# Eight-deep rings in the first expert layer, four banks for the last shared tiles, and an attention whose plain neighbour sum runs one tile ahead

## The chip, the cores and the metric

One core of a Trainium2 chip runs the whole program. The metric is the device time of one execution in microseconds (us). Engines are named as the profile names them: PE is the matrix engine (PEld its weight loads), DVE, ACT and POOL the vector, scalar and GpSimd engines, SP the engine that issues most DMAs.

## The reference

Two blocks, each a graph layer and a layer of experts, with residual additions, on 2048 nodes of 256 values in float32:

```python
x = x + gnn0(layernorm(x), adj)                 # masked sum over neighbours, divided by the row's sum
x = x + ffn0(layernorm(x)[None])[0]             # 64 experts, top 2, hidden size 128, and a shared expert
x = x + gnn1(layernorm(x), adj, adj)            # attention over neighbours
x = x + ffn1(layernorm(x)[None])[0]             # 8 experts, top 2, hidden size 256, layer norm on results
```

The two layers that the change touches, cut to the mathematics:

```python
# ffn0: each node goes to two of 64 experts; the shared expert takes every node
h = silu(einsum('ecd,edh->ech', buf, w1)) * einsum('ecd,edh->ech', buf, w3)
y = einsum('ech,ehd->ecd', h, w2)
routed = (y_pairs.reshape(-1, K, d) * top_scores[..., None]).sum(axis=1)
shared = silu(xf @ sw1) * (xf @ sw3) @ sw2
# gnn1
h = x @ W_sa
scores = (h @ a_sa[0, :256])[:, None] + (h @ a_sa[0, 256:])[None, :]
e = where(adj != 0, exp(-leaky_relu(scores, 0.01)), 0.0)
x_a = (e / (e.sum(1, keepdims=True) + 1e-5)) @ h      # the attention product
x_b = adj @ (x @ W_gcnb) + b_gcnb                     # the plain neighbour sum
attn_a = sigmoid(concatenate([adj @ x, x], 1) @ Wa.T + ba)   # attn_b with Wb, bb
out = sigmoid(attn_a * x_a + attn_b * x_b)
```

## The kernel before

The nodes are cut into 16 tiles of 128 (`NT`). Each engine has one list of instructions, written by hand; the engines meet through semaphores only, so the order of each list is the order of the code. `sweep` writes a function `..._step(t, c, i)` as straight code for the first and last values of `t` and as a loop between them (`i` counts the loop's turns); within a step, the work of several neighbouring `t` stands together.

The stages follow one another: first graph layer, routing, first experts, shared expert and combination, projection, attention, second routing, second experts, final addition.

**First experts** (64 of them, at most 96 rows each, in the usual case). For expert t:
- SP loads its rows into one of four places of `xio` (`load_x`, L342) and its weights into one of eight places (`load_w`, L321). Both are issued in `expert_loads0` (L350): the rows of t+4 once the transposes of expert t are done, the weights of t+8 once the last product of expert t is done. U is 4 and V is 8.
- PE transposes the rows (`tr_x`, L1492), multiplies them by w1 and w3 (`hidden0`, L1498) and the gated result by w2 (L1517). Its step holds the transposes of t+1, the hidden products of t and the last product of t-1. In every eighth step a tile of the shared expert is put in (`shared_hidden` L1432, `shared_down` L1446): tiles 6 to 11.
- ACT copies the transposed rows (L659) and takes tanh (L665); DVE gates (L1001, L1004) and copies the result into one of four other places of `xio` (`copy_y`, L1010), which waits until the result four experts before has left.
- POOL makes the places of the result rows from the last column of the loaded rows (`pair_index`, L497) and sends the results to memory (`scatter0`, L503).

**Shared tiles 12 to 15 and combination.** The hidden products alternate between PSUM banks 6 and 7, and each waits until DVE has gated the tile two before. DVE's loop over 16 tiles (`combine`, L1088, statistics L1118, a normalised row) has gate 15 and the additions 14 and 15 among its first turns. ACT takes the square root of each tile's variance (L712; its function needs a table load after the tanh functions), normalises, and copies the transposed tiles (L604) for the projection on PE (L1568, L1570).

**Attention** (`attention_step`, 16 tiles). For tile t, PE's `attend` makes the plain neighbour sum (L1597: 16 matmuls of `adj_buf` with `rowsQ` into bank 2 or 3) and then the attention product (L1353: 16 matmuls of `inc_buf` with `rowsP` into bank 0 or 1), then the transposes of the normalised row of tile t-2 (L1383) and the logits of t-3. DVE makes the weights e (L1227, L1229, L1236, with exponentials on ACT) and, in `finish_nodes` (L1240 on), the gates, the bias, the division and the sum; the output tanh follows on ACT (L740), and `normalise_row` (L1133) in a later step. `attend(t)` waits for `sums_ready` of tile t-2, since both of its banks are read there:

```python
            def attend(t, turn, half, reused):
                if reused:
                    pe.wait_ge(s["sums_ready"], t - 1)
                pe.wait_ge(adj_in[half], 16 * turn + 16)
```

## Time and profile before

| what | value |
|---|---|
| runs of the kernel, median of 3 (lowest to highest) | 788.82 us (787.68 to 790.5) |
| the profiled execution | 787.53 us |
| its span | 785.8 us |
| mean granted clock of PE in it | 0.951 |
| PE busy in the span | 665.9 us (85%) |
| DVE, ACT, POOL busy | 497.3, 321.5, 256.1 us |
| HBM traffic | read 88.74 MB, written 26.14 MB |

The difference between 787.53 and 785.8 lies around the span. Times in the trace count from the start of the span; a busy time is the time in which an engine executes, and the chain of waits is followed back from the last instruction to what released each step. The granted clock is given as a share of full speed.

### The profile page before, as it was taken

To read this page: it belongs to the slowest core of one execution; us is meant where nothing else is said; L and a number is where in the kernel's file an instruction comes from. 1 tells how busy PE (TensorE), PEld (TensorE's weight loads), DVE (VectorE), ACT (ScalarE), POOL (GpSimd) and SP (SyncE) were. 2 spreads that over 40 slices of the span, in tenths; PEclk is the share of its full clock that TensorE was granted. 3 is DMA by queue.
4 is the path that set the end of the run, shared out by engine and by line. 5 is a ranking of instruction groups with operands and counts; after the bars stand their busy time and mean duration, and the time that the engine had idled before them with its cause. 6 is when DMAs were issued, how large, how long until landed. Compare 5 with 4: busy or idle time off the path is not lost.

```text
span 785.8 us, 14518 instructions
## 1 busy us (share of the span) xinstructions
PE 665.9 (85%) x3939; PEld 567.6 (72%) x3940; DVE 497.3 (63%) x1341; ACT 321.5 (41%) x674; POOL 256.1 (33%) x349
## 2 busy tenths in 40 slices
PE   0999999998889998979898999999999517999840
PEld 0788888886767777868786888888888416777630
DVE  5688888864444444585588667767763482756547
ACT  5555665122222222258324334424433204766620
POOL 2007888853455544400000000000000005777740
PEclk9999999999999999989999999999999756999985
DMA  9996436014788888370711221311310302232328
GB/s 342 294 290 198 148 134 248 34 68 130 244 246 242 259 246 256 89 274 1 262 60 60 100 82 60 113 68 60 113 67 13 122 0 62 83 103 91 95 67 301
DMA packets 55637, 112.41 MB, mean 143 GB/s; under 512 B 8807, under 2 KB 35707, under 8 KB 51242
## 3 DMA queue, kind: packets, MB, share of 16 engines
q1 hardware_dynamic: 42986, 87.87, 34.5%
q0 software_dynamic: 8352, 17.73, 7.0%
q10 hardware_dynamic: 4256, 6.29, 2.3%
q8 instruction: 19, 0.31, 0.2%
q14 instruction: 24, 0.20, 0.1%
HBM read 88.74 MB, written 26.14 MB: 146 GB/s over the span
## 4 chain that ended last, share of the span: by engine, by line
PE 53%; DVE 15%; DMA 11%; issue 9%; POOL 5%; SPq 3%; ACT 2%; DVEq 1%; POOLq 0%; ACTq 0%
PE bank L1597 12%; PE bank L1353 11%; PE bank L1367 7%; DMA xio<-x_dram 7%; PE bank L1498 4%; PE banks L1432 2%; PE bank L1568 2%; PE bank L1570 2%; DMA adj_buf<-xn_dram,idx_t 2%; PE bank L1517 2%; PE bank L1492 2%; PE bank L1634 2%; POOL adj_buf L538 2%; DVE inc_buf L833 1%; DVE negs L1229 1%
## 5 line engine op out<-in xcount | busy, mean ns | idle before, releaser
L1597 PE MATMUL bank<-rowsQ,adj_buf 128*128 128x258 f32 x512 | 116.7, 386 | 0.0
L1353 PE MATMUL bank<-rowsP,inc_buf 128*128 128x257 f32 x512 | 113.8, 379 | 1.7 <-DVE inc_buf L1236 1.7
L1367 PE MATMUL bank<-rowsP,inc_buf 128*128 128x257 f32 x480 | 110.6, 382 | 0.0
L1353 PEld LDWEIGHTS bank<-rowsP,inc_buf 128*128 128x128 f32 x512 | 96.8, 189 | 16.4 <-DVE inc_buf L1236 2.1
L1597 PEld LDWEIGHTS bank<-rowsQ,adj_buf 128*128 128x128 f32 x512 | 96.8, 191 | 14.4
L554 POOL COPY idx_t<-tab 128x1 int32<-128x1 int32 x8 | 1.6, 196 | 323.6 <-DVEq L1223 323.6
L1367 PEld LDWEIGHTS bank<-rowsP,inc_buf 128*128 128x128 f32 x480 | 88.7, 190 | 11.6
L503 POOL DMA_INDIRECT pairs_dram<-xio,idx_t x64 | 60.5, 946 | 69.5 <-DVE xio L1010 54.9
L659 ACT ACTIVATE xT_t<-bank 128x192 f32<-128x192 f32 (+1 forms) x103 | 35.7, 348 | 72.5 <-PE bank L1492 71.3
L727 ACT ACTIVATE negs<-negs 128x2048 f32<-128x2048 f32 x16 | 30.6, 1911 | 67.3 <-DVE negs L1229 67.3
L1001 DVE SCALAR_TENSOR_TENSOR av<-th,bank 128x96 f32<-128x96 f32 x64 | 16.2, 253 | 65.5 <-ACT th L665 64.8
L546 POOL DMA_INDIRECT pairs_dram<-adj_buf,pair_t x39 | 40.1, 1028 | 20.4 <-issue 10.3
L1634 PE MATMUL bank<-xT_t,wm 128*128 128x128 f32 x312 | 44.7, 288 | 0.0
L538 POOL DMA_INDIRECT adj_buf<-xn_dram,idx_t x39 | 37.8, 970 | 12.5 <-issue 7.6
L1634 PEld LDWEIGHTS bank<-xT_t,wm 128*128 128x128 f32 x312 | 39.5, 199 | 1.9 <-ACT xT_t L659 0.2
L1492 PEld LDWEIGHTS bank<-ident,xio 96*128 96x128 f32 x128 | 14.6, 141 | 36.0 <-DMA xio<-x_dram 27.6
L1236 DVE SCALAR_TENSOR_TENSOR inc_buf<-adj_buf,negs 128x2048 f32<-128x2048 f32 x16 | 36.6, 2287 | 4.9 <-ACT negs L727 4.0
L740 ACT ACTIVATE th<-av 128x256 f32<-128x256 f32 x16 | 6.7, 417 | 80.6 <-DVE av L1250 80.6
L476 POOL DMA_INDIRECT x_dram<-xio,slot x32 | 34.6, 1081 | 13.9 <-issue 8.0
L1244 DVE TENSOR_SCALAR att<-att 128x2 f32<-128x2 f32 x16 | 2.7, 169 | 56.1 <-PE bank L1353 52.6
L1227 DVE TENSOR_TENSOR negs<-slbc,rowsQ 128x2048 f32<-128x2048 f32 x16 | 36.7, 2292 | 1.6
L1492 PE MATMUL bank<-ident,xio 96*128 96x96 f32 x128 | 23.1, 263 | 16.7 <-DMA xio<-x_dram 15.5
(250 smaller groups left out, 1391.2 us busy)
## 6 DMA issues: line engine op xcount, KB each, us to landing
adj_buf<-in_adjb SPq DMA_DIRECT2D x24, 1024.0 KB, 4.9
wm<-in_moe SPq DMA_DIRECT2D x32, 384.0 KB, 4.2
w_sb<-in_moe SPq DMA_DIRECT2D x32, 384.0 KB, 4.3
w_sb<-in_adjb SPq DMA_DIRECT2D x8, 1024.0 KB, 6.8
x_dram<-rowsQ SPq DMA_DIRECT2D x8, 771.0 KB, 11.7
xio<-x_dram SPq DMA_DIRECT2D x64, 96.4 KB, 3.5
inc_buf<-pairs_dram SPq DMA_DIRECT2D x16, 256.0 KB, 5.0
w_sb<-in_w ACTq DMA_DIRECT2D x2, 2048.0 KB, 12.8
```

The source lines that it names most:

```text
L476: pool.indirect_dma_start(out=x0_dram, out_offset=bass.IndirectOffsetOnAxis(ap=slot4[:, r, k:k + 1], axis=0), in_=xio[:, 2 * r + k, :], in ...
L503: pool.indirect_dma_start(out=pairs[0], out_offset=bass.IndirectOffsetOnAxis(ap=idx_t[0:M0, v, 0:1], axis=0), in_=xio[0:M0, U + u, 0:D], i ...
L538: pool.indirect_dma_start(out=xg1[:, u, :], out_offset=None, in_=xn1_dram, in_offset=bass.IndirectOffsetOnAxis(ap=idx_t[:, u, 0:1], axis=0 ...
L546: pool.indirect_dma_start(out=pairs[1], out_offset=bass.IndirectOffsetOnAxis(ap=pair_t[:, u, 0:1], axis=0), in_=y1_sb[:, u, :], in_offset= ...
L659: act.activation(xT_t[:, half, :, 0:rows], bank[half][:, 0:D].rearrange("p (c n) -> p c n", c=DC)[:, :, 0:rows], ACT.Copy).then_inc(m[laye ...
L1227: link(dve.tensor_tensor(v(negs[:, :]), slbc[:, bass.ds(t * P, P)].unsqueeze(1).to_broadcast([P, NT, P]), rowsQ[:, :, DA + 3:DA + 4].to_br ...
L1236: dve.scalar_tensor_tensor(out=inc_buf[:, half, :], in0=adj_buf[:, half, :], scalar=0.0, in1=negs[:, :], op0=ALU.not_equal, op1=ALU.mult). ...
L1353: last = pe.matmul(dst[:, 0:cols], lhs[:, half, j * P:(j + 1) * P], rhs[:, j, 0:cols], start=(j == 0), stop=(j == NT - 1))
L1367: last = pe.matmul(bank[2 + half][:, 0:D + 1], inc_buf[:, half, j * P:(j + 1) * P], rowsP[:, j, 0:D + 1], start=(j == 0), stop=(j == NT - 1))
L1492: last = pe.transpose(bank[half][:, c * P:c * P + n], rows[0:n, c * P:(c + 1) * P], ident[0:n, 0:n])
L1597: last = pe.matmul(bank[2 + half][:, 0:DA], adj_buf[:, half, j * P:(j + 1) * P], rowsQ[:, j, 0:DA], start=(j == 0), stop=(j == NT - 1))
L1634: last = pe.matmul(bank[2 + half][:, c * P:(c + 1) * P], w1_t[:, half, k * H1 + c * P:k * H1 + (c + 1) * P], xT_t[:, half, k, :], start=(k ...
```

## The change

Rows and results of the first experts get eight places each. The rows take all of `xio`; the results move to `y8`, a view of `slbc`, which holds nothing else before the projection. SP loads the rows of experts 0 to 7 ahead of the loop and then those of t+8 and the weights of t+8 together. `y_out` has eight semaphores, and `pair_index(t)` on POOL now waits for the landed result of t-8. The second experts use `y_out` in place of `y1_out`, counted on from `PAST`.

```diff
+        y8 = slbc[:, :].rearrange("p (v d) -> p v d", v=V)
...
-            for u in range(U):
-                load_x(u, u)
+            for v in range(V):
+                load_x(v, v)
...
-                if within(t + U, E0):
+                if within(t + V, E0):
                     sp.wait_ge(m[0]["tr_done"], t + 1)
                     sp.wait_ge(m[0]["idx_ready"], t + 1)
-                    load_x(t + U, c % U)
-                if within(t + V, E0):
+                    load_x(t + V, c % V)
                     sp.wait_ge(m[0]["y_done"], t + 1)
                     load_w(t + V, c % V)
...
-                pool.wait_ge(xg_in[c % U], 16 * turn + 16)
+                pool.wait_ge(xg_in[c % V], 16 * turn + 16)
+                wait(pool, y_out[c % V], 16 * turn)
...
-                wait(dve, y_out[c % U], 16 * turn)
-                dve.tensor_copy(xio[0:M0, U + c % U, 0:D], bank[4 + c % 2][0:M0, 0:D]).then_inc(m[0]["y_ready"], 1)
+                wait(dve, y_out[c % V], 16 * turn)
+                dve.tensor_copy(y8[0:M0, c % V, :], bank[4 + c % 2][0:M0, 0:D]).then_inc(m[0]["y_ready"], 1)
```

On SP, at the start of the first experts, `order` of the two programs reads as follows (L343 and L345 are the row loads, L321 and L323 the weight loads). Before:

```order
L343 DMA xio<-x_dram 96x257 [waits rows_out2,rows_out3,rows_out1,rows_out0]
L343 DMA xio<-x_dram 96x257 x3
L84 UNCONDITIONAL_BRANCH
L84 ISA
L343 ISA [waits idx_ready_0,tr_done_0]
L343 DMA xio<-x_dram 96x257
L321 ISA [waits y_done_0]
```

Now:

```order
L345 DMA xio<-x_dram 96x257 [waits rows_out2,rows_out3,rows_out1,rows_out0]
L345 DMA xio<-x_dram 96x257 x7
L84 UNCONDITIONAL_BRANCH
L84 ISA
L345 ISA [waits idx_ready_0,tr_done_0]
L345 DMA xio<-x_dram 96x257
L323 ISA [waits y_done_0]
```

Four row loads more stand ahead of the loop, and inside it the order of the two loads is the same, each row load being for an expert four further on.

The last shared tiles use banks 6, 7, 2 and 3 (`late`), with the down products of tiles 14 and 15 in banks 4 and 5; DVE's gate 15 stands ahead of the combination's loop; ACT takes one square root of a constant after the last tanh, and in its loop the root of tile t stands behind `keep_proj` and `normalise_mid`:

```diff
+        late = [bank[6], bank[7], bank[2], bank[3]]
...
-            shared_hidden(12, 12, bank[6], 2)
-            shared_hidden(13, 13, bank[7], 2)
+            for n in range(12, 15):
+                shared_hidden(n, n, late[n - 12], 4)
             shared_down(12, 0, bank[0], 2)
-            shared_hidden(14, 14, bank[6], 2)
+            shared_hidden(15, 15, late[3], 4)
             shared_down(13, 1, bank[1], 2)
-            shared_hidden(15, 15, bank[7], 2)
-            shared_down(14, 0, bank[0], 2)
-            shared_down(15, 1, bank[1], 2)
+            shared_down(14, 0, bank[4], 2)
+            shared_down(15, 1, bank[5], 2)
...
+            act.activation(rsl[:, 0:1], eps_sb[:, 0:1], ACT.Sqrt)
...
+            shared_gate(15, late[3], 1, 2)
             for t in range(NT):
                 if t == 1:
-                    shared_gate(15, bank[7], 1, 2)
-                    shared_add(14, 14, bank[0])
+                    shared_add(14, 14, bank[4])
```

On PE, from hidden 12 on (`banks67<-xT,sw13_sb` are hidden products, half a tile in each pair of rows; `bank0<-sw2_sb,negs` are down products). Before:

```order
L1432 MATMUL banks67<-xT,sw13_sb 128x128 [waits y_ready_0,x_ready_0,shared_gated,shared_added]
L1432 MATMUL banks67<-xT,sw13_sb 128x128 x7
L1432 MATMUL banks67<-xT,sw13_sb 128x128 [waits shared_gated]
L1432 MATMUL banks67<-xT,sw13_sb 128x128 x7
L1446 MATMUL bank0<-sw2_sb,negs 128x256 [waits shared_added,shared_gated]
L1446 MATMUL bank0<-sw2_sb,negs 128x256
L1432 MATMUL banks67<-xT,sw13_sb 128x128 [waits shared_gated]
L1432 MATMUL banks67<-xT,sw13_sb 128x128 x7
L1446 MATMUL bank1<-sw2_sb,negs 128x256 [waits shared_added,shared_gated]
L1446 MATMUL bank1<-sw2_sb,negs 128x256
L1432 MATMUL banks67<-xT,sw13_sb 128x128 [waits shared_gated]
L1432 MATMUL banks67<-xT,sw13_sb 128x128 x7
```

Now:

```order
L1445 MATMUL banks67<-xT,sw13_sb 128x128 [waits y_ready_0,x_ready_0,shared_gated,shared_added]
L1445 MATMUL banks67<-xT,sw13_sb 128x128 x7
L1445 MATMUL banks67<-xT,sw13_sb 128x128 [waits shared_gated]
L1445 MATMUL banks67<-xT,sw13_sb 128x128 x7
L1445 MATMUL bank2<-xT,sw13_sb 128x128 [waits shared_gated]
L1445 MATMUL bank2<-xT,sw13_sb 128x128 x7
L1459 MATMUL bank0<-sw2_sb,negs 128x256 [waits shared_added,shared_gated]
L1459 MATMUL bank0<-sw2_sb,negs 128x256
L1445 MATMUL bank3<-xT,sw13_sb 128x128 [waits shared_gated]
L1445 MATMUL bank3<-xT,sw13_sb 128x128 x7
L1459 MATMUL bank1<-sw2_sb,negs 128x256 [waits shared_added,shared_gated]
L1459 MATMUL bank1<-sw2_sb,negs 128x256
```

The hidden products of tile 14 stand ahead of the down product of 12, and those of 15 ahead of the down product of 13.

In the attention, `attend` is cut in two: the step of tile t begins with the neighbour sum of t+1, which waits for `pa_used` of t-1 (DVE has read the sum), and goes on with the attention product of t, which waits for `sums_ready` of t-2. On DVE the part of `finish_nodes` that needs only the neighbour sum becomes `gated_sums(t+1)`, ahead of `finish_nodes(t)`; on ACT the gates of t+1 stand ahead of the output tanh of t.

```diff
+            def neighbours(t, turn, half, reused):
                 if reused:
-                    pe.wait_ge(s["sums_ready"], t - 1)
+                    pe.wait_ge(s["pa_used"], t - 1)
                 pe.wait_ge(adj_in[half], 16 * turn + 16)
...
             def attention_step(t, c, i):
+                if within(t + 1, NT):
+                    neighbours(t + 1, i + (c + 1) // 2, (c + 1) % 2, c >= 1)
                 if within(t, NT):
-                    attend(t, i + c // 2, c % 2, c >= 2)
+                    attend(t, c % 2, c >= 2)
...
+            def gated_sums(t, half):
+
+                dve.wait_ge(s["gates_tanh_done"], 2 * t + 2)
+                wait(dve, s["out_tanh_done"], t - 1)
+                link(dve.tensor_scalar(att[:, half, 0:2], att[:, half, 0:2], 0.5, 0.5, ALU.mult, ALU.add))
+                link(dve.tensor_tensor(av[:, half, :], bank[2 + half][:, 0:D], bgcn_sb[:, :], ALU.add))
+                dve.tensor_scalar(av[:, half, :], av[:, half, :], att[:, half, 1:2], None, ALU.mult).then_inc(s["pa_used"], 1)
+
             def finish_nodes(t, half):
                 dve.wait_ge(s["pe_done"], t + 1)
-                dve.wait_ge(s["gates_tanh_done"], 2 * t + 2)
-
-                link(dve.tensor_scalar(att[:, half, 0:2], att[:, half, 0:2], 0.5, 0.5, ALU.mult, ALU.add))
                 link(dve.tensor_scalar(att[:, half, 2:3], bank[half][:, D:D + 1], 1e-5, None, ALU.add))
                 link(dve.reciprocal(att[:, half, 3:4], att[:, half, 2:3]))
                 link(dve.tensor_tensor(att[:, half, 2:3], att[:, half, 3:4], att[:, half, 0:1], ALU.mult))
-                link(dve.tensor_tensor(av[:, half, :], bank[2 + half][:, 0:D], bgcn_sb[:, :], ALU.add))
-                link(dve.tensor_scalar(av[:, half, :], av[:, half, :], att[:, half, 1:2], None, ALU.mult))
+                dve.wait_ge(s["pa_used"], t + 1)
```

On PE at the start of the attention (bank2 and bank3 hold neighbour sums, bank0 and bank1 attention products). Before:

```order
L1597 MATMUL bank2<-rowsQ,adj_buf 128x258 [waits adj_in0,proj_used]
L1597 MATMUL bank2<-rowsQ,adj_buf 128x258 x15
L1353 MATMUL bank0<-rowsP,inc_buf 128x257 [waits e_ready]
L1353 MATMUL bank0<-rowsP,inc_buf 128x257 x15
L1597 MATMUL bank3<-rowsQ,adj_buf 128x258 [waits adj_in1]
L1597 MATMUL bank3<-rowsQ,adj_buf 128x258 x15
L1353 MATMUL bank1<-rowsP,inc_buf 128x257 [waits e_ready]
L1353 MATMUL bank1<-rowsP,inc_buf 128x257 x15
L1597 MATMUL bank2<-rowsQ,adj_buf 128x258 [waits adj_in0,sums_ready]
L1597 MATMUL bank2<-rowsQ,adj_buf 128x258 x15
L1353 MATMUL bank0<-rowsP,inc_buf 128x257 [waits e_ready]
L1353 MATMUL bank0<-rowsP,inc_buf 128x257 x15
```

Now:

```order
L1609 MATMUL bank2<-rowsQ,adj_buf 128x258 [waits adj_in0,proj_used]
L1609 MATMUL bank2<-rowsQ,adj_buf 128x258 x15
L1609 MATMUL bank3<-rowsQ,adj_buf 128x258 [waits adj_in1]
L1609 MATMUL bank3<-rowsQ,adj_buf 128x258 x15
L1366 MATMUL bank0<-rowsP,inc_buf 128x257 [waits e_ready]
L1366 MATMUL bank0<-rowsP,inc_buf 128x257 x15
L1609 MATMUL bank2<-rowsQ,adj_buf 128x258 [waits adj_in0,pa_used]
L1609 MATMUL bank2<-rowsQ,adj_buf 128x258 x15
L1366 MATMUL bank1<-rowsP,inc_buf 128x257 [waits e_ready]
L1366 MATMUL bank1<-rowsP,inc_buf 128x257 x15
L1609 MATMUL bank3<-rowsQ,adj_buf 128x258 [waits adj_in1,pa_used]
L1609 MATMUL bank3<-rowsQ,adj_buf 128x258 x15
```

Each neighbour sum stands ahead of the attention product of the tile before its own. A semaphore (`totals_read`) between two DVE instructions after the attention is gone too.

## Rows read from the trace of the kernel before

**Rows 1.** The page of the profile, its part 1.
```profile
...
PE 665.9 (85%) x3939; PEld 567.6 (72%) x3940; DVE 497.3 (63%) x1341; ACT 321.5 (41%) x674; POOL 256.1 (33%) x349
...
```

**Rows 2.** The chain that ended last, 206 to 240: start us, us, what.
```profile
...
207.21 3.76 DMA xio<-x_dram
...
213.60 0.17 PE bank L1492 x2
213.77 0.89 PE bank L1498 x8
214.67 0.43 PE bank L1517 x2
...
222.65 1.81 PE banks L1432 x16
...
230.72 0.86 PE banks L1446 x4
...
```

**Rows 3.** The waits, 188 to 322: us in total, times, longest us.
```profile
...
PEld bank L1492 <- DMA xio<-x_dram: 27.6, 35, 2.1
...
DVE xio L1010 <- PE bank L1517: 9.1, 6, 1.5
...
PEld bank L1492 <- issue: 4.9, 6, 1.3
...
```

**Rows 4.** The timeline, hidden products at both ends of the first experts: start, us.
```profile
...
184.99 1.13 PE L1498 MATMUL bank<-xT_t,wm 128*128 128x96 f32 x8 [0.25 <-ACT xT_t L659]
...
321.22 1.03 PE L1498 MATMUL bank<-xT_t,w_sb 128*128 128x96 f32 x8
...
324.55 3.81 PE L1432 MATMUL banks<-xT,sw_sb 128*128 128x128 f32 x32 [0.71 <-DVE xio L1010]
...
```

**Rows 5.** The DMA view, 186 to 322: totals, and KB and us to landing.
```profile
...
DMA packets 17625, 31.92 MB, mean 235 GB/s; under 512 B 3452, under 2 KB 9181, under 8 KB 17618
...
xio<-x_dram SPq DMA_DIRECT2D x59, 96.4 KB, 3.6
...
```

**Rows 6.** Busy time by stretch of the span; its first line names the columns.
```profile
...
core 0: us, PE busy (x) PEld busy (x) DVE busy (x) ACT busy (x) POOL busy (x), PEclk, DMA share, GB/s
185.00:324.50 139.50, 122.21 (x884) 100.28 (x884) 61.29 (x214) 38.99 (x133) 70.31 (x124) 1.00 0.75 230
196.00:206.00 10.00, 8.82 (x66) 7.12 (x65) 3.92 (x14) 2.43 (x9) 4.88 (x10) 1.00 0.86 261
...
342.00:346.00 4.00, 4.00 (x12) 3.14 (x11) 3.25 (x12) 2.13 (x7) 0.00 (x0) 0.50 1.07 344
...
```

**Rows 7.** The timeline, 318 to 352: shared tiles, combination, first projection.
```profile
...
332.66 1.01 DVE L1088 SCALAR_TENSOR_TENSOR xs<-inc_buf,wts,xs 128x256 f32<-128x256 f32 x2
...
334.43 1.28 ACT L712 ACT_TABLE_LOAD   x1 [0.34 <-DVE mv L1118]
...
340.40 0.36 ACT L604 ACTIVATE xT_t<-bank 128x256 f32<-128x256 f32 x1
...
341.03 1.91 PE L1568 MATMUL bank<-wc_sb,xT_t 128*128 128x256 f32 x4
...
```

**Rows 8.** The timeline, 376 to 443: the first products of the attention.
```profile
...
377.17 6.82 PEld L1597 LDWEIGHTS bank<-rowsQ,adj_buf 128*128 128x128 f32 x32
...
386.13 6.81 PEld L1353 LDWEIGHTS bank<-rowsP,inc_buf 128*128 128x128 f32 x32 [2.13 <-DVE inc_buf L1236]
...
424.06 0.41 DVE L1133 TENSOR_SCALAR xio<-xs,mvl,rsl 128x256 f32<-128x256 f32 x1
...
424.52 0.20 PEld L1383 LDWEIGHTS bank<-ident,xio 128*128 128x128 f32 x2 [3.77 <-DVE xio L1133]
...
433.24 6.92 PEld L1353 LDWEIGHTS bank<-rowsP,inc_buf 128*128 128x128 f32 x32
...
```

**Rows 9.** The timeline, 585 to 665: VectorE after the attention's last product.
```profile
...
615.50 0.17 DVE L1244 TENSOR_SCALAR att<-att 128x2 f32<-128x2 f32 x1 [9.75 <-PE bank L1353]
...
617.14 0.48 DVE L1250 SCALAR_TENSOR_TENSOR av<-bank,att,av 128x256 f32<-128x256 f32 x1
...
```

More of the change, by code:

```diff
@@ L411, in _ @@
             for v in range(V):
-                sp.wait_ge(y1_out[v], 16 * len(range(v, T1, V)))
+                sp.wait_ge(y_out[v], PAST + 16 * len(range(v, T1, V)))
             for r in range(NT // 2):
@@ L503, in scatter0 @@
                 pool.indirect_dma_start(out=pairs[0], out_offset=bass.IndirectOffsetOnAxis(ap=idx_t[0:M0, v, 0:1], axis=0),
-                                        in_=xio[0:M0, U + u, 0:D], in_offset=None,
-                                        bounds_check=PAIRS - 1, oob_is_err=False).then_inc(y_out[u], 16)
+                                        in_=y8[0:M0, v, :], in_offset=None,
+                                        bounds_check=PAIRS - 1, oob_is_err=False).then_inc(y_out[v], 16)
             def expert_step0(t, c, i):
                 if within(t, E0):
-                    pair_index(t, c, 2 * i + c // U)
+                    pair_index(t, c, i + c // V)
                 if within(t - 2, E0):
-                    scatter0(t - 2, (c - 2) % U, (c - 2) % V)
+                    scatter0(t - 2, (c - 2) % V)
             sweep(pool, expert_step0, 0, 8, E0, E0 + 2, V)
-            for u in range(U):
-                pool.wait_ge(y_out[u], 16 * (E0 // U))
+            for v in range(V):
+                pool.wait_ge(y_out[v], PAST)
             def overflow_scatters():
@@ L687, in _ @@
             for n in range(12, 16):
-                shared_tanh(n, bank[6 + n % 2], n % 2, 2)
+                shared_tanh(n, late[n - 12], n % 2, 2)
+            act.activation(rsl[:, 0:1], eps_sb[:, 0:1], ACT.Sqrt)
             act.wait_ge(s["gnn_in"], 1)
@@ L716, in _ @@
                     normalise_mid(t - 1)
+                if t < NT:
+                    act.wait_ge(s["stats_ready"], 1 + NT + t + 1)
+                    act.activation(rstd[:, t:t + 1], mv[:, t, 1:2], ACT.Sqrt, bias=eps_sb[:, 0:1]).then_inc(s["rstd_ready"], 1)
                 if 0 <= t - 2 < NT:
@@ L731, in gates @@
                 act.wait_ge(s["pa_done"], t + 1)
-                wait(act, s["sums_ready"], t)
+                wait(act, s["sums_ready"], t - 1)
                 for k in range(2):
@@ L742, in _ @@
             exp_e(0)
+            act.wait_ge(s["vab_ready"], 1)
+            gates(0, 0)
             exp_e(1)
-            act.wait_ge(s["vab_ready"], 1)
             def attention_step(t, c, i):
@@ L1029, in overflow_rows @@
                 dve.wait_ge(m[0]["y_done"], E0)
-                for u in range(U):
-                    dve.wait_ge(y_out[u], 16 * (E0 // U))
+                for v in range(V):
+                    dve.wait_ge(y_out[v], PAST)
                 ex, cm, pr, nv = (tot[:, j, :] for j in range(4))
@@ L1264, in _ @@
             exponents(1)
+            gated_sums(0, 0)
             attention(1, 0, 1, False)
@@ L1267, in _ @@
             dve.wait_ge(s["slbc_ready"], 4)
+            gated_sums(1, 1)
             finish_nodes(0, 0)
@@ L1279, in attention_step @@
                     normalise_row(t - 2, c)
+                if within(t + 1, NT):
+                    gated_sums(t + 1, (c + 1) % 2)
                 if within(t, NT):
                     finish_nodes(t, c % 2)
-            sweep(dve, attention_step, 1, 3, NT - 3, NT + 2, 2, own, 20)
+            sweep(dve, attention_step, 1, 3, NT - 3, NT + 2, 2, own, 18)
             choose1()
@@ L1590, in _ @@
             pe.wait_ge(s["proj_used"], NT)
-            def attend(t, turn, half, reused):
+            def neighbours(t, turn, half, reused):
                 if reused:
-                    pe.wait_ge(s["sums_ready"], t - 1)
+                    pe.wait_ge(s["pa_used"], t - 1)
                 pe.wait_ge(adj_in[half], 16 * turn + 16)
```

50 lines of the change are left out of this document (26 added, 24 removed).

## The prediction

> **What bounds the kernel now.** I read the page first. PE works 85% of the span [rows 1], so what counts is where it idles, and whether it is then next in line. The chain of waits shows that in the first experts: a piece in which PE waits 3.76 us for a row load, among pieces of PE work of 0.17 (transposes), 0.89 (hidden) and 0.43 us (last product) per expert, with 1.81 and 0.86 us for a shared tile [rows 2]. The view of waits puts a number on it: between 188 and 322 PE's weight loads wait 35 times, 27.6 us in all, for `xio<-x_dram`, and 4.9 us in 6 cases for nothing that shows, one per turn of the loop (at most 1.3 us) [rows 3]. In the attention the timeline shows two idle times at its start and then a row of products without gaps [rows 8]; at its end PE is done and DVE finishes alone [rows 9]. Those are the places that the change can touch.
>
> **Part 1, the rings.** A step of PE without a wait takes 0.17 + 0.89 + 0.43 = 1.49 us, a shared tile 1.81 + 0.86 = 2.67 us [rows 2]. The hidden products of expert 0 start at 184.99, those of expert 63 at 321.22 [rows 4]. Without waits the second time would be 184.99 + 63 x 1.49 + 6 x 2.67 = 184.99 + 93.9 + 16.0 = 294.9, which is 26.3 us earlier. The row load is now issued seven steps ahead of its use, 7 x 1.49 = 10 us, against a landing of 3.6 us [rows 5], so the waits for it go. What is late next: (a) the ends of the loop's turns. 4.9 us stand there [rows 3]; part of that may be waits for rows under another name, so the cost lies between 0 and 4.9, and I take 6 x 0.4 = 2.4, the middle. The Trainium skill ("Advanced Engine Details and Errata", Control Flow Timing) gives about 108 ns for a compare-and-branch; by that six turns would cost 0.65 us, and the kernel would be 1.8 us faster than I say; the longest such wait here, 1.3 us, speaks for more than a branch. (b) The DMA engines. From 185 to 324.5 they are busy 0.75 at 230 GB/s [rows 6], so 307 GB/s when always busy. The 31.92 MB [rows 5] then need 104 us; the same stretch, 136 - 22.9 = 113.1 us once it is shorter, offers more, but not much: per expert 1.63 us, above PE's 1.49 in a plain step and below its mean with the shared tiles, 1.74. Eight places of each kind even that out; I take 1.0 us for leftover waits, between 0 and the 13 us of rival B, near the lower end as the mean decides. (c) POOL is busy 70.3 us in the stage, 1.1 us per expert, DVE 61.3 and ACT 39.0 [rows 6]: below 1.49 each, at no cost; the cover is thinnest on POOL. DVE's result copy waits for PE alone, never for a result on its way out [rows 3], so the ring of results gives nothing by itself. The new POOL wait for result t-8 costs nothing as long as results land in less than six steps, 9 us; that copy never waited at four steps of today, 8.7 us. Four more row loads ahead of the loop are issued while PE still has work, at nothing. Gain: 26.3 - 2.4 - 1.0 = **22.9 us**.
>
> **Part 2, shared tiles and combination.** The hidden products of two tiles take 3.81 us [rows 4]. PE has the same matmuls in another order, so it ends them when it did. But the down product of 13 now stands behind hidden 15: DVE's addition of 13 comes half of 3.81 = 1.9 us later, and with gate 15 (0.4 us, as DVE's other pass over 256 columns, 0.41 [rows 8]) ahead of the loop the first `combine`, before at 332.66 [rows 7], starts 2.3 us later. Against that, the table load of 1.28 us at 334.43, which lies between the first statistics and the first copy at 340.40 [rows 7], is done behind the last tanh, where ACT has time. 2.3 - 1.3 = 1.0, and 0.1 for ACT's new order, in which the first copy waits for the roots of later tiles: **+1.1 us** on the first projection (341.03 [rows 7]), all of it stage time, since PE has nothing else to do. Bounds: the table load won and nothing lost, -1.3; the shift of 2.3 with one more wait of that kind, +3. The granted clock is 0.50, which is 1.2 GHz, from 342 to 346 [rows 6], where the first projections run behind PE's idle time. That idle time stays, so I leave the clock as it is.
>
> **Part 3, attention.** Before: PE starts the plain sum of tile 0 at 377.17 (6.82 us) and its first attention product at 386.13, after 2.13 us of idle time for DVE's `inc_buf`. Three tiles on, it needs the normalised row of tile 0, which DVE has at 424.06 + 0.41 = 424.47; it has idled 3.77 us by then, makes the transposes from 424.52 (0.20), and then one neighbour sum, up to the next attention product at 433.24: 8.5 us where the same sum took 6.8, which I read as a lower clock behind the idle time [rows 8]. So seven products and sums and the transposes are done at 433.24. Now the sum of tile 1 fills the first hole, and from 377.17 on PE works without a gap: seven pieces of 6.95 us (6.81 to 6.92 in the rows, and the change between them) end at 425.8, the transposes at 426.0: **-7.2 us**. The condition is that DVE has e of each tile and the row of tile 0 in time. DVE's list has the same work in nearly the same order, and of what it waits for only product 0 comes later (391.1 + 6.9 = 398.0 in place of 393.1, with 26 us still to go), so I keep its 424.47, 1.3 us ahead of PE. After that PE is the bound as before, with the same work per tile. Bounds: with a late row some 3.8 + 1.7 us can stay; more than 7.2 + 1.0 can't come. I take the full value, as each piece is read from a neighbouring row.
>
> **Part 4, the end.** After the last product DVE needs from 615.50 to 617.14 + 0.48 = 617.62, 2.12 us, for seven instructions [rows 9]; four remain, three small ones of 0.17 and the sum of 0.48, in all 0.99 and the steps between them: 1.07. A gain of **1.05 us** (bounds 0.5 and 1.6, by what the links between them cost). The semaphore that is gone stands between two instructions of DVE behind this and is worth nothing that I can see.
>
> **Sum.** -22.9 + 1.1 - 7.2 - 1.05 = -30.05, from the profiled execution's 787.53 to 757.5. The median of the runs is 1.3 us above that execution, so the forecast is **758.8 us**.
>
> **Rivals.** A is the forecast, 0.70.
> B, the DMA engines bind in the first experts, 0.14. For: from 196 to 206 they moved 261 GB/s at 0.86 busy [rows 6]; should that be all they reach in this mix of small rows, weights and scattered results, 31.92 MB take 122.3 us, so that the stretch from 186 ends at 308.3 in place of 322 - 22.9 = 299.1, 9.2 us later, and with the last loads' landing of 4 us (3.6 for a row [rows 5]) in the open up to 13: 768 to 772. Against: 344 GB/s was reached from 342 to 346 [rows 6], on other transfers. The Trainium skill ("DMA: Bandwidth & Descriptors", Specifications) gives a limit of about 358 GB/s to a core; by that the stretch's data need an estimated 89 us and B cannot be. The trace reaches 344 elsewhere, and nothing in it shows that rate for this mix. On the rows alone, 307 GB/s when busy against 282 wanted (31.92 MB in 113.1 us) leave B the smaller chance.
> C, the attention keeps a hole, 0.11. The margin of 1.3 us between PE and the row of tile 0 is thin; DVE now does `gated_sums` of tiles 0 and 1 ahead of its e work of later tiles. A wait there brings the long sum back, and 3 to 5 of the 7.2 us are lost (3.8 of idle time is the most, 1.7 the clock): 762 to 764.
> D, the change doesn't do what it says, 0.03: the waits named after row loads are really waits for something that stays (rows landing late since memory is slow in answering, whatever the lead). Then PE's 27.6 us stay in good part: 775 to 787.
> E, slower, 0.02: POOL's new wait. `pair_index(t)` stands ahead of the scatter of t-2 on the same queue, and now waits for the landing of the result of t-8: six experts lie in that circle. It decides when landing and issue together take over 6 x 2.29 = 13.7 us (a stage of 64 x 2.29 = 146.7 us is 7.2 longer than 139.5 and takes all that parts 2 to 4 give). At 15 us a step is 2.5 us, the stage 160 us, 20.5 more than before, and the time 787.53 + 20.5 - 7.15 + 1.3 = 802. Against: the copy of t, which needs t-4 landed four steps of 139.5 / 64 = 2.18 us on, never waited for it [rows 3].
>
> **Numbers.** About 0.3% (2.4 us) is what a measurement of this kernel can tell from no change. All cases but E are faster by more, bar a part of D: 0.97 faster, 0.01 same, 0.02 slower. The range: below, the loop ends free (2.4), part 2 at its best (2.4) and 1.0 of leftover waits gone make 753, and 1 for the runs, 752; above it takes in C and most of B's way, to 770.
>
> **What would show it.** Rings: waits of PE's weight loads for `xio<-x_dram` below 3 us in all, those for "issue" at L1492 between 0 and 5 us, hidden products of expert 63 near 298 (B: above 308, with a DMA share near 1 and waits for weights too; E: a POOL wait for a DMA ahead of its index instruction). Part 2: no table load between the first statistics and the first copy; first projection near 341.03 - 22.9 + 1.1 = 319.2. Attention: no idle time ahead of the first attention product and of the transposes, every sum near 7 us; C shows as idle time ahead of the transposes and a longer sum behind them. End: four instructions of DVE behind the last product, in 1.1 us. The prediction is wrong if expert 63 is not within 295 to 302, if a tile of the attention in its steady part takes another time than before, or if a stage behind the attention moves, all of which I hold unchanged.

## The result and the profile after

The changed kernel takes 752.33 us, the median of four runs (750.54 to 753.58), against 788.25 us for the kernel before (787.08 to 790.5, four runs). The ratio is 0.9539, 95% interval 0.9509 to 0.957: 35.9 us faster, where 30 were forecast. It was faster in the places forecast, but by 6 us more. The median stands at the lower edge of the range given (752 to 770), and the profiled execution, 750.54 us and the shortest of the four, below it. From its page, the first line and part 1:

```profile
span 748.7 us, 14519 instructions
...
PE 650.5 (87%) x3939; PEld 566.6 (76%) x3940; DVE 496.6 (66%) x1341; ACT 321.5 (43%) x675; POOL 255.5 (34%) x349
...
```

The answers to [rows 2 to 4], the first experts. First the view of waits between 188 and 300 (us in total, times, longest):

```profile
...
DVE av L1006 <- ACT th L667: 38.6, 56, 1.5
...
POOL pairs_dram L505 <- DVE slbc L1015: 29.6, 20, 8.6
...
POOL pairs_dram L505 <- issue: 13.6, 43, 0.4
...
PEld bank L1530 <- DVE g_t L1009: 0.9, 1, 0.9
...
PE bank L1530 <- DVE g_t L1009: 0.5, 1, 0.5
POOL pairs_dram L505 <- DMA pairs_dram<-slbc,idx_t: 0.3, 1, 0.3
```

Nothing stands in it for PE's transposes (now L1505), neither a wait for `xio<-x_dram` nor one for "issue": before there were 27.6 and 4.9 us [rows 3]. Next the timeline, hidden products of expert 0:

```profile
...
183.88 1.13 PE L1511 MATMUL bank<-xT_t,wm 128*128 128x96 f32 x8 [0.26 <-ACT xT_t L661]
...
```

and those of expert 63, with the first shared products behind them:

```profile
...
293.72 1.03 PE L1511 MATMUL bank<-xT_t,w_sb 128*128 128x96 f32 x8
...
297.11 3.14 PE L1445 MATMUL banks<-xT,sw_sb 128*128 128x128 f32 x26 [0.77 <-DVE slbc L1015]
...
```

From the first row to 293.72 it is 109.84 us, before 136.23 [rows 4], and the sum of the prediction without its deductions, 93.9 + 16.0, is 109.9. The windows view of this stretch (us, busy time with count of PE, PEld, DVE, ACT and POOL, then clock, DMA share and GB/s):

```profile
...
186.00:290.00 104.00, 104.00 (x827) 95.92 (x827) 55.94 (x195) 36.54 (x124) 65.02 (x115) 1.00 0.94 301
196.00:206.00 10.00, 10.00 (x81) 9.27 (x80) 5.45 (x19) 3.14 (x12) 5.60 (x11) 1.00 1.03 345
...
```

and the DMA view from 186 to 290:

```profile
...
DMA packets 16963, 31.27 MB, mean 301 GB/s; under 512 B 3283, under 2 KB 8581, under 8 KB 16958
...
xio<-x_dram SPq DMA_DIRECT2D x55, 96.4 KB, 4.4
pairs_dram<-slbc,idx_t POOLq DMA_INDIRECT x58, 5.5
...
```

The DMA engines are now busy 0.94 at 301 GB/s over 104 us, and reach 345 GB/s. Rows land in 4.4 us (3.6 before [rows 5]), scattered results in 5.5 us, both medians of the loads whose landing the view knows; for rows it says 3.4 us in the kernel rings below, whose experts run the same, so this difference is not shown to come from the fuller engines.

The answers to [rows 7], the combination up to the first projection:

```profile
...
305.79 1.28 ACT L691 ACT_TABLE_LOAD   x1
...
307.38 1.00 DVE L1093 SCALAR_TENSOR_TENSOR xs<-inc_buf,wts,xs 128x256 f32<-128x256 f32 x2
...
313.54 0.36 ACT L606 ACTIVATE xT_t<-bank 128x256 f32<-128x256 f32 x1
...
313.95 1.65 PE L1580 MATMUL bank<-wc_sb,xT_t 128*128 128x256 f32 x3 [0.36 <-ACT xT_t L606]
...
```

The table load starts 1.6 us ahead of the first `combine`. Counted from hidden 63, `combine` comes at 13.66 us, before at 11.44; the first projection at 20.23, before at 19.81 [rows 4, 7].

The answers to [rows 8], weight loads at the start of the attention, and DVE's normalised row:

```profile
...
349.01 13.78 PEld L1609 LDWEIGHTS bank<-rowsQ,adj_buf 128*128 128x128 f32 x64
...
362.82 6.92 PEld L1366 LDWEIGHTS bank<-rowsP,inc_buf 128*128 128x128 f32 x32
...
395.47 0.41 DVE L1138 TENSOR_SCALAR xio<-xs,mvl,rsl 128x256 f32<-128x256 f32 x1
...
397.58 0.36 PEld L1396 LDWEIGHTS bank<-ident,xio 128*128 128x128 f32 x2
...
397.91 2.26 PEld L1609 LDWEIGHTS bank<-rowsQ,adj_buf 128*128 128x128 f32 x11
...
```

Two plain sums stand together (64 loads), no idle time is shown ahead of the transposes at 397.58, and the row of tile 0 (395.47 + 0.41) is 1.7 us ahead of them. From the first load to the end of these transposes it is 48.90 us, with seven products and sums as before, where it was 433.24 - 377.17 = 56.07 [rows 8].

The answers to [rows 9], VectorE behind the last product, the first and the last of four:

```profile
...
580.07 0.16 DVE L1254 TENSOR_SCALAR att<-bank 128x1 f32<-128x1 f32 x1 [3.84 <-PE bank L1366]
...
580.65 0.48 DVE L1258 SCALAR_TENSOR_TENSOR av<-bank,att,av 128x256 f32<-128x256 f32 x1
...
```

1.06 us, before 2.12.

Both spans taken apart at the same places, in us:

| stretch | before | after | difference | forecast |
|---|---|---|---|---|
| start to hidden 0 | 184.99 | 183.88 | -1.11 | 0 |
| hidden 0 to hidden 63 | 136.23 | 109.84 | -26.39 | -22.9 |
| hidden 63 to first projection | 19.81 | 20.23 | +0.42 | +1.1 |
| first projection to attention | 36.14 | 35.06 | -1.08 | 0 |
| attention to last product | 238.33 | 231.06 | -7.27 | -7.2 |
| last product to its sum | 2.12 | 1.06 | -1.06 | -1.05 |
| the rest | 168.18 | 167.57 | -0.61 | 0 |
| span | 785.8 | 748.7 | -37.1 | -30.05 |

"Attention" counts from the first weight load of the first plain sum, and "the rest" is everything behind DVE's last sum. So the open questions were the 3.5 us in the experts, what the half clock (PE at 1.2 GHz, a granted clock of 0.50) does to the projection, and what of this each part of the change brings.

### The profile page after: what moved, and what is told of

Same layout as the page of the kernel before. It is cut to its first block, busy times and chain, and to the rows that moved or that the text cites. A ratio compares the mean times of both kernels' runs of the same rounds, so it can differ in the third digit from the quotient of the medians.

```text
span 748.7 us, 14519 instructions
## 1 busy us (share of the span) xinstructions
PE 650.5 (87%) x3939; PEld 566.6 (76%) x3940; DVE 496.6 (66%) x1341; ACT 321.5 (43%) x675; POOL 255.5 (34%) x349
## 3 DMA queue, kind: packets, MB, share of 16 engines
q1 hardware_dynamic: 42986, 87.87, 35.9%
## 4 chain that ended last, share of the span: by engine, by line
PE 66%; DVE 11%; issue 8%; POOL 6%; DMA 5%; SPq 1%; ACT 1%; DVEq 0%; ACTq 0%; POOLq 0%
PE bank L1609 15%; PE bank L1366 15%; PE bank L1511 8%; PE bank L1380 8%; PE bank L1530 4%; DMA adj_buf<-xn_dram,idx_t 2%; PE bank L1580 2%; PE bank L1582 2%; PE banks L1445 2%; PE bank L1505 2%; POOL adj_buf L540 2%; DVE inc_buf L838 2%; PE bank L1445 1%; PE bank L1653 1%; POOL pick_k L463 1%
## 5 line engine op out<-in xcount | busy, mean ns | idle before, releaser
L1609 PE MATMUL bank<-rowsQ,adj_buf 128*128 128x258 f32 x512 | 114.8, 382 | 0.0
L505 POOL DMA_INDIRECT pairs_dram<-slbc,idx_t x64 | 60.5, 945 | 43.5 <-DVE slbc L1015 29.6
L1233 DVE SCALAR_TENSOR_TENSOR negs<-negs 128x2048 f32<-128x2048 f32 x16 | 36.7, 2292 | 0.5
L606 ACT ACTIVATE xT_t<-bank 128x256 f32<-128x256 f32 x48 | 18.0, 376 | 39.1 <-PE bank L1396 39.1
L1511 PE MATMUL bank<-xT_t,wm 128*128 128x96 f32 x256 | 33.9, 276 | 0.3 <-ACT xT_t L661 0.3
```

Source lines behind the costliest of these rows:

```text
L505: pool.indirect_dma_start(out=pairs[0], out_offset=bass.IndirectOffsetOnAxis(ap=idx_t[0:M0, v, 0:1], axis=0), in_=y8[0:M0, v, :], in_offse ...
L1233: dve.scalar_tensor_tensor(out=negs[:, :], in0=negs[:, :], scalar=0.01, in1=negs[:, :], op0=ALU.mult, op1=ALU.min).then_inc(s["exponents_r ...
L1511: last = pe.matmul(bank[2 + half][:, v * P:v * P + n], w[:, v * D + k * P:v * D + (k + 1) * P], xT_t[:, half, k, 0:n], start=(k == 0), sto ...
L1609: last = pe.matmul(bank[2 + half][:, 0:DA], adj_buf[:, half, j * P:(j + 1) * P], rowsQ[:, j, 0:DA], start=(j == 0), stop=(j == NT - 1))
```

## The experiments

**One part alone.** Three kernels are the one before with one part each of the change; each diff shows only the lines by which the part is known. First, all lines of the change in the first experts (rings):

```diff
+        xg_in = [sem(f"xg_in{i}") for i in range(V)]
+        y_out = [sem(f"y_out{i}") for i in range(V)]
```

> The kernel before with the rings of eight for rows and results alone. In the changed kernel hidden products of expert 0 to those of 63 took 109.8 us against 136.2 before, 63 x 1.49 + 6 x 2.67 = 109.9 with nothing for the ends of the loop's turns. Theory: the 4.9 us named 'issue' before were waits for rows too, and the rings alone give all of this: 109.8 us between the two, 26.4 us less, ratio 0.9665 (762 us). Rival: the ends of the turns cost 2.4 us and the changed kernel got those back elsewhere; then 112 to 113 us, and 764 to 765.

Measured: 761.21 us, ratio 0.963 (0.9594 to 0.9666). Hidden 0 stands at 184.68 in its trace, and the last hidden products at

```profile
...
294.52 1.03 PE L1500 MATMUL bank<-xT_t,w_sb 128*128 128x96 f32 x8
...
```

109.84 us between the two, to the hundredth the changed kernel's time, and no wait of PE for a row. The rings alone do it, with the same six turns of PE's loop, and the ends of the turns cost nothing that shows. The rival falls.

Second, the attention's lines and the freed semaphore (att):

```diff
+                if within(t + 1, NT):
+                    neighbours(t + 1, i + (c + 1) // 2, (c + 1) % 2, c >= 1)
```

> The kernel before with the attention's reordering alone (and the small change of semaphores behind it). Theory: 7.3 us at the start of the attention and 1.06 us at its end, 8.3 together: ratio 0.9894, 780 us. Rival: part of this came only because the projection ended in another state (DVE or clock) in the changed kernel; then less than 7 us from the first plain sum to the last product.

Measured: 778.24 us, ratio 0.9856 (0.9819 to 0.9893). From the first plain sum to the last sum of DVE it takes 232.13 us against 240.45, 8.32 less, the two figures of the changed kernel together (7.27 + 1.06). The time is 8.4 to 14.3 us lower by the interval, a little more than that; in its trace the experts took 2.4 us longer than before, and the projection and the stages at both ends 3.5 less, which the change doesn't explain (the projection below). The part is worth 8.3 us.

Third, the four banks and the new orders of DVE and ACT (shared):

```diff
-            shared_hidden(12, 12, bank[6], 2)
+            for n in range(12, 15):
+                shared_hidden(n, n, late[n - 12], 4)
```

> The kernel before with the four banks, the new order of the last shared tiles and of ACT alone. In the changed kernel hidden 63 to the first projection took 0.4 us more than before, the first projection to the attention 1.1 us less, the half clock lasting 6.7 us in both. Theory: the two together are worth -0.7 us, ratio 0.999. Rival (my forecast): +1.1 us, ratio 1.0014, the 1.1 us less in the projection being chance of one execution.

Measured: 788.87 us, ratio 0.9994 (0.997 to 1.0018): no difference that can be measured, and the interval holds both expectations. Hidden 63 to first projection took 20.17 us. In the kernels with this part and its early square root it is 20.16 to 20.35 (poolwait4 apart, whose experts end otherwise), in those without it (before, rings, att) 19.74 to 19.81: it delays the first projection by 0.4 us.

The three parts add up. By the stages it is 26.4 + 8.3 - 0.4 = 34.3 us, and the 2.8 us that are missing from the 37.1 of the table are spoken of below. By the three ratios it is 3.7 + 1.4 + 0.1 = 5.2% against 4.6% for the whole change; the intervals, 0.2 to 0.4% to either side of each, are wide enough for that difference.

**How far ahead a row has to be loaded (the lead).** The changed kernel with the rows loaded 4, 5 or 6 experts ahead, still in eight places (for 4):

```diff
-            for v in range(V):
+            for v in range(4):
                 load_x(v, v)
...
-                if within(t + V, E0):
+                if within(t + 4, E0):
...
-                    load_x(t + V, c % V)
+                    load_x(t + 4, (c + 4) % V)
+                if within(t + V, E0):
```

> The changed kernel, but rows are loaded four experts ahead as before, still into eight places. Theory: how early the load is issued is what counts; the waits come back, hidden 0 to 63 near 136 us, about 26 us slower than the changed kernel (778). Rival: places and the order on SP count, not the lead; then the changed kernel's 752.

Measured: 777.82 us, ratio 0.9861 (0.9813 to 0.991), 136.49 us from hidden 0 to 63. In the waits from 188 to 320:

```profile
...
PEld bank L1506 <- DMA xio<-x_dram: 28.6, 37, 2.2
...
PEld bank L1506 <- issue: 5.2, 6, 1.1
...
```

The wait is back in full with all eight places there, and with it the one named "issue", 5.2 us in six cases. It is the lead that counts.

> The changed kernel with rows loaded five experts ahead in place of eight. At four the time from hidden 0 to hidden 63 was 136.5 us with 28.6 us of waits of PE's weight loads for rows, at eight 109.84 with none. The row load of t+4 leaves behind the last product of t-1, some 3 us of steps ahead of its use, against a landing of 3.7 us; one expert more gives 4.5 us. Theory: nearly all of the waits go: 110 to 114 us, kernel 752 to 757. Rival: landings late by several us now and then decide, and depth eight is needed; then over 118 us.

Measured: 759.1 us, ratio 0.9643 (0.9626 to 0.9661), 115.78 us. The waits between 188 and 300:

```profile
...
PEld bank L1506 <- DMA xio<-x_dram: 7.6, 17, 1.1
...
PEld bank L1506 <- issue: 1.6, 4, 0.5
...
```

Neither number was met: the stage lies between the two expectations, 5.9 us above the changed kernel, and the time 2 us above the range of the theory. The waits named "issue" shrink together with the named ones. One step of lead takes 21 us of the 26.6 away.

> The changed kernel with rows loaded six experts ahead. Hidden 0 to hidden 63: 136.5 us at four, 115.8 at five (with 7.6 us of waits for rows), 109.84 at eight. Theory: one more step of 1.5 us covers what is late at five: 109.8 to 111 us, and the last two places are worth nothing at this load. Rival: some landings are later still, 112 us or more.

Measured: 753.61 us (two runs), ratio 0.9556 (0.9512 to 0.9601), 110.60 us, with 0.9 us of waits for rows in two cases and none for "issue" at the transposes. A lead of six would nearly do: 136.49, 115.78, 110.60 and 109.84 us at 4, 5, 6 and 8.

**The ring of results.** Results in four places, DVE's copy waiting for t-4, POOL's index without its new wait:

```diff
-                wait(pool, y_out[c % V], 16 * turn)
...
-                wait(dve, y_out[c % V], 16 * turn)
-                dve.tensor_copy(y8[0:M0, c % V, :], bank[4 + c % 2][0:M0, 0:D])
+                wait(dve, y_out[c % U], 16 * turn)
+                dve.tensor_copy(y8[0:M0, c % U, :], bank[4 + c % 2][0:M0, 0:D])
```

> The changed kernel with the results in four places, DVE's copy waiting for the result of t-4 as before, POOL's index without a wait; rows stay in eight. Results now take 5.5 us from issue to landing, four steps are 6 to 7 us. Theory: the ring of results is worth nothing or next to nothing: 109.8 to 111 us, kernel 752 to 753. Rival: at the faster pace the copy begins to wait for t-4 and PE with it: above 113 us.

Measured: 751.87 us, ratio 0.9549 (0.9533 to 0.9564), 109.90 us. DVE's copy now does wait for results on their way out, as the rival had it, but PE does not wait with it. From the waits between 188 and 300:

```profile
...
DVE slbc L1014 <- DMA pairs_dram<-slbc,idx_t: 2.7, 6, 0.7
...
```

The four added places for results bring nothing; they replace those that the eight for rows take from `xio`.

**POOL's new wait where it decides.** The same with a wait of POOL for the result of t-4:

```diff
                 pool.wait_ge(xg_in[c % V], 16 * turn + 16)
+                wait(pool, y_out[c % U], 16 * (2 * turn + (1 if c % V >= U else 0)))
```

> results4 with POOL's new wait at half its distance: the index of t waits for the landed result of t-4 on the same queue as the scatter of t-2, so a circle of two experts. Theory (rival E of the prediction, moved to where it decides): a step takes at least half of a landing and its issue, (4 to 5.5 + 1.2) / 2 = 2.6 to 3.3 us, in place of 1.72 on average: 166 to 213 us from hidden 0 to 63, kernel 808 to 855, slower than before. Rival: POOL is far enough ahead of PE for this to stay hidden: 752 to 760.

Measured: 801.44 us, ratio 1.016 (1.0123 to 1.0198), slower than the kernel before by some 13 us; 156.42 us from hidden 0 to 63, 2.5 us a step. The direction was right, both numbers lie below their ranges (166 to 213, 808 to 855). The waits from 190 to 330:

```profile
...
DVE slbc L1015 <- DMA pairs_dram<-slbc,idx_t: 77.8, 47, 2.4
...
PEld bank L1530 <- DVE g_t L1009: 26.7, 28, 1.8
...
POOL idx_t L499 <- DMA pairs_dram<-slbc,idx_t: 10.0, 12, 1.3
...
```

This is the circle of rival E, moved to a distance of two experts: DVE's copy, POOL's index and PE behind them all wait for landed results. Two steps are 5.0 us, near the 4.5 us that a result takes to land in this trace. The mean clock over the stage is 0.93 here, against 1.00 before and in the changed kernel; PE waits, but no run tells what share of the lost time that adds. At six experts' distance POOL's index never waits for a result; its one wait of that kind, 0.3 us at the scatter, stands in the rings alone too.

**How full the DMA engines are.** One load of 128 KB more in every second step of SP; it brings 128 x 256 values of the weights into `rowsQ`, which nobody reads there:

```diff
+                    if c % 2 == 0:
+                        sp.wait_ge(back_in[c // 2], 16 * i + 16)
+                        more(t, c // 2)
```

> The changed kernel with one more load of 128 KB in every second expert step (four places of rowsQ, waited for before the projection writes there), 12% more bytes. In the changed kernel the DMA engines are busy 93% in the first experts. Theory: they are nearly full, so the stage is now bound by them: 0.556 + 0.066 MB per expert at some 335 GB/s is 1.86 us, 117 us from hidden 0 to 63 in place of 109.8, kernel about 760, with waits for weights or rows. Rival: a busy share near 1 does not mean that they are full, and nothing changes (109.8, 752).

Measured: 755.0 us, ratio 0.9586 (0.9563 to 0.9608), 111.84 us. Its windows, and its waits from 188 to 296:

```profile
...
186.00:290.00 104.00, 103.69 (x817) 94.34 (x817) 55.52 (x194) 35.95 (x123) 64.32 (x113) 1.00 1.00 328
196.00:206.00 10.00, 10.00 (x81) 9.27 (x79) 5.54 (x20) 3.47 (x12) 5.58 (x10) 1.00 1.05 352
...
```

```profile
...
PEld bank L1517 <- DMA xio<-x_dram: 3.6, 8, 0.7
...
```

The engines now count as busy all the time, and move 328 GB/s in place of 301; the stage is 2.0 us longer, not 7. My theory was mostly wrong: at a share of 0.94 there was still room for 9% more in these 104 us, though not quite for nothing.

**The table load.** The changed kernel without `act.activation(rsl[:, 0:1], eps_sb[:, 0:1], ACT.Sqrt)`:

> The changed kernel without ACT's early square root of a constant, so that the table load of 1.28 us is back between the first statistics and the first copy. Theory: first projection 1.28 us later after hidden 63, 21.5 in place of 20.2; the half clock begins at the same time, so it lies over 1.28 us less of the projection, which takes 0.64 us less: 0.6 us more in all, not measurable in the time. Rival: ACT waits there anyhow and the table load is hidden: 20.2 us.

Measured: 754.04 us, ratio 0.9559 (0.9523 to 0.9594). The first `combine` and the table load in its timeline:

```profile
...
308.02 0.99 DVE L1092 SCALAR_TENSOR_TENSOR xs<-inc_buf,wts,xs 128x256 f32<-128x256 f32 x2
...
309.77 1.28 ACT L718 ACT_TABLE_LOAD   x1 [3.36 <-DVE mv L1122]
...
```

First projection 21.32 us behind hidden 63, 1.1 later than with the early root; the projection stage 34.83 in place of 35.06. So the load was on the path, and taking it off brings about 0.9 us up to the attention (55.29 against 56.15). The medians, 754.04 and 752.33, are not far enough apart to show that by themselves.

**The half clock.** PE runs at half clock (1.2 GHz) for some us around the first projections. Two kernels put products that nobody reads into its idle time: 2.8 us behind the last shared tile (warm, the first added lines), and 1 us more behind each of the first two pairs of transposes (warm2, all added lines):

```diff
             shared_down(15, 1, bank[5], 2)
+            for n in range(3):
+                shared_half(12, bank[6], n % 2)
...
                     transposes(NT + t, t % 2, xn_t[:, t % 2, :])
+                if t < 2:
+                    shared_half(12, bank[6], t)
```

> The changed kernel with 24 products more on PE behind the last shared tile (part of hidden 12 once more into bank 6, read by nobody), 2.8 us in its idle time before the first projection. PE ran at half clock for 6.8 us there in five of six traces. Theory: without the idle time the clock stays up, the first projections are faster, and first projection to attention takes 34 us or less in place of 35.1: 1 to 2 us less in all. Rival: the clock falls anyway, in the idle time that is left, and the products delay the first transposes: 0 to +1 us.

Measured: 751.66 us, ratio 0.9538 (0.9518 to 0.9559). The clock fell later and for 3.4 us instead of 6.8, but 3.3 of those lay in the projection, which took 35.18 us: the rival's case.

> Warm with eight more products of 1 us each part behind the first two pairs of transposes of the projection, so that PE is busy up to its first projection. In nine traces the projection stage took 33.5 us and half of the time at half clock behind its start (2.5 to 5.5 us). Theory: without idle time the clock stays at 1.0, the stage takes 33.5 to 33.8 us and not 35.1; about 1.5 us less in all, 750 to 751. Rival: the clock falls all the same, as in warm (3.4 us), and nothing is won.

Measured: 750.68 us, ratio 0.9519 (0.9488 to 0.955). The windows of its last idle time and of ten us from its first projection (us, PE busy, clock, DMA share, GB/s):

```profile
...
308.00:314.00 6.00, 5.64 (x45) 1.00 1.02 401
314.34:324.34 10.00, 10.00 (x54) 1.00 0.74 241
...
```

PE is busy 5.64 of the 6 us ahead of 314, and the clock stays at 1.00. In the changed kernel the same six us:

```profile
...
308.00:314.00 6.00, 2.05 (x9) 0.68 1.04 417
...
```

The stage from first projection to attention takes 33.45 us, 1.6 less than in the changed kernel. It is the fastest kernel of the study by its stages; by the medians (752.33 and 750.68, spreads of 2 to 3 us) the two can't be told apart.

Ten us from the first projection, in the kernel before and in the changed one (the same columns):

```profile
...
core 0: us, PE busy (x), PEclk, DMA share, GB/s
341.03:351.03 10.00, 10.00 (x38) 0.73 0.70 228
...
```

```profile
...
313.95:323.95 10.00, 10.00 (x44) 0.85 0.66 205
...
```

A mean clock of 0.73 over ten us, with levels of 0.5 and 1, is 10 x 0.27 x 2 = 5.4 us at half clock, 0.85 is 3.0. The stage took 36.14 and 35.06 us. Less half of the time at half clock both are 33.5 (33.44, 33.56). The same sum gives 33.45 to 33.53 in each of the twelve other traces (0 us in warm2, 2.4 in att, 5.2 in stress). So the -1.08 us of the table is where the half clock happened to begin: 1.4 us ahead of the first projection before, 3.8 us ahead of it in the changed kernel (6.8 less what lies behind).

## Why the prediction was right and wrong

**Direction and places** held: 26.4 of the 37.1 us lie where PE waited for rows, 8.3 in the attention, no rival showed. The sizes didn't, and by one of its own signs the prediction is wrong: expert 63 stands at 293.72, not within 295 to 302.

**The step that failed** is (a) of part 1, "4.9 us stand there [rows 3]; part of that may be waits for rows under another name, so the cost lies between 0 and 4.9, and I take 6 x 0.4 = 2.4, the middle." All of it was waits for rows: with a lead of eight the same loop has no such row (rings, after, results4), at a lead of four it is back in the changed kernel (5.2 us, lead4), at five it is 1.6 us, and the stage takes 109.84 us against 109.9 summed without it. So the term was 0. The value at the end of the range was right, and there was a sign against the middle: the end of a turn should cost alike each time, but the row has 1.3 us at the longest where the mean is 0.8, and the timeline of before shows six values from 0.37 to 1.29. The rule of the Trainium skill ("Advanced Engine Details and Errata", Control Flow Timing), an estimated 0.65 us for six branches, was nearer than mine; no trace here shows even that.

**(b), 1.0 us of leftover waits,** was wrong as well: none for rows or weights is left. The two terms are 3.4 of the 3.5 us by which the experts beat the forecast. Behind (b) stands rival B. I took "230 GB/s at a share of 0.75" for 307 GB/s at a share of 1. The rows of after show 345 GB/s in ten us at a share of 1.03, and stress 328 over 104 us. The rate per busy share rises under load, so a share taken when engines wait for work is a poor measure of what they can carry. The Trainium skill ("DMA: Bandwidth & Descriptors", Specifications) would have left B out with its limit of about 358 GB/s. The ten us of the experts shown above stay below it (352 GB/s in stress), though single slices of 2.6 us in the DMA view of after reach 363 and 364. And from 308 to 314 the changed kernel moves 417 GB/s, above that limit and near the 425 that the same page has as measured with one core (Measured).

**Part 2** was forecast at +1.1 and measured at +0.42 up to the first projection. The late `combine` was right (2.3 forecast, 2.22 measured), the table load nearly (1.28 forecast, 1.1 by late_table). Two terms were mis-sized. The first projection no longer stands behind the transposes of tile 1, 0.2 us (copy to projection 0.63 us before [rows 7], 0.41 after). And ACT's new order, which I had cost 0.1, gives 0.5. Before and after, from the root of tile 2 to the first copy:

```profile
...
339.71 0.29 ACT L712 ACTIVATE rstd<-mv,eps_sb 128x1 f32<-128x1 f32 x1 [1.39 <-DVE mv L1118]
339.91 0.59 ACT L695 ACTIVATE xio<-xs,nbias,rstd 128x256 f32<-128x256 f32 x1
...
```

```profile
...
313.34 0.29 ACT L719 ACTIVATE rstd<-mv,eps_sb 128x1 f32<-128x1 f32 x1 [0.48 <-DVE mv L1123]
...
```

Both roots wait for DVE. Before, the normalisation of tile 1 stood between root and copy (339.71 to 340.40), now it is done ahead of the root and the copy follows at once (313.34 to 313.54). Late_table, with the new order and the late table load, has 7.24 us from the first `combine` to the first copy against 7.74 before and 6.16 after: the same 0.5 for the order and 1.1 for the load. 2.2 - 1.1 - 0.5 - 0.2 is the +0.4.

**The clock** I left "as it is". It fell in both, for 6.8 us, but a stage pays only for what lies in it: -1.08 us here by chance. Together with 1.7 us at both ends of the program that is 2.8 us of the difference between these two executions that no part of the change is shown to make: over the 14 traces hidden 0 stands at 183.7 to 185.0, and the rest takes 166.4 to 170.2, and neither goes with a part of the change. "A stage behind the attention moves" was a sign of being wrong; by that scatter the 0.6 us don't tell.

**Part 3 and part 4** were right in mechanism and size: 7.17 us up to the transposes against 7.2, a margin of 1.7 us against 1.3, 1.06 against 1.05 at the end. The lower clock that I read from a long sum [rows 8] is there. From a view of windows of the kernel before:

```profile
...
425.00:428.40 3.40, 3.40 (x9) 2.68 (x8) 3.23 (x7) 1.49 (x2) 0.00 (x0) 0.50 0.11 39
...
```

Half of 3.4 us is the 1.7 that the sum behind PE's idle time took longer (8.5 for 6.8). The same 3.4 us stand there in rings and shared, and in none of the traces with the new attention, so they went with the idle time. The steady part takes 182.3 us before and 182.2 after.

**The execution that the sum was made against** was a good one in the experts. From hidden 0 to 63 it took 136.23 us; att and shared, whose experts are the same, took 138.62 and 140.16. So against the medians the rings are probably worth more than the 26.4 of this pair (27.6 us between the medians in the run rings), and the lead takes that scatter away: 109.84 us in five kernels (after, rings, warm, warm2, late_table).

**Rival E** was rightly held improbable, and its circle is real: at two experts' distance it costs 46.6 us.

**Read wrongly, without harm to the sum.** The 3.76 us of [rows 2] are the row load itself on the chain; PE's longest wait for one is 2.1 us [rows 3]. And a row load leaves six steps ahead of its use, not seven: SP issues that of t+8 about 0.8 us behind the last product of t-1. In the changed kernel's timeline the one for expert 27 is issued at 218.90 and used at 229.54. The 10 us came out right by luck, the median of 10.0 being six steps and their share of shared tiles. The same count for the kernel before gives three steps, 4.5 us, for a load that lands in 3.6, and would have had no wait to explain; by the right one it is two.

## What to carry to other kernels

When a ring is too short, look at the lead, not at the places: count the steps between the event that lets the load go and its use, and leave room beyond the median landing; here two steps (3 us, landings of 3.6 to 3.8) lost 26 us, one step more lost 6, two more 1. The places still have to be there for the loads to land in. Waits without a name at the place where a named wait recurs probably belong to it; a run with more lead tells. And before crediting a part of a change with a microsecond, see whether the clock's low stretch merely lies elsewhere: here half its length inside the projection, where PE is busy throughout, was the price.

## What was not expected of the hardware

In 14 traces the stretch at half clock around the first projections lasted 6.8 us in eleven, 3.4 us in two, and was absent in one, warm2, where PE had been kept busy 5.64 of 6 us. Where it lasted 6.8 us it began 1.4 to 4.2 us ahead of the first projection, also between kernels whose work there is the same.

DMA engines at a busy share of 0.94 took 9% more traffic for 2.0 us of a stage of 110; PE's waits for rows were then 0.7 us at the longest.
